# State space layer: no products with the zero state, the out projection ahead of a group's first gate, a chunk's heads in one block

**Profiler page.** One profiled execution on the slowest core, in us unless ns is written; L12 is line 12 of the kernel. 1 busy time (PEld: TensorE's weight loads), 2 busy tenths in 40 slices (PEclk: granted clock), 3 DMA queues, 4 the chain that ended last, 5 costly groups with the idle time before them and its releaser, 6 DMA issues.

```text
span 4080.8 us, 61636 instructions
## 1 busy us (share of the span) xinstructions
PE 3809.3 (93%) x18088; PEld 2768.1 (68%) x18088; DVE 2732.6 (67%) x5102; ACT 1686.5 (41%) x3555; POOL 1805.8 (44%) x1993
## 2 busy tenths in 40 slices
PE   7899899799999999979979998996999999999797
PEld 5444588577777777767754446874777777777586
DVE  4576455678777787764546754556778777787545
ACT  1344411355555555541214443114555555555412
POOL 2111444266555665643221124433666655665432
PEclk9767799899999999989987768998999999999899
DMA  4120111011010111001051301101111100110111
GB/s 104 31 49 27 34 48 40 24 37 35 29 27 25 31 36 28 23 26 57 24 116 27 61 15 33 48 32 34 27 37 31 31 21 25 36 34 18 52 39 36
DMA packets 84630, 151.95 MB, mean 37 GB/s; under 512 B 16488, under 2 KB 18616, under 8 KB 84432
## 3 DMA queue, kind: packets, MB, share of 16 engines
q1 hardware_dynamic: 80784, 142.23, 13.1%
q10 hardware_dynamic: 3648, 7.34, 0.7%
HBM read 119.37 MB, written 4.19 MB: 30 GB/s over the span
## 4 chain that ended last, share of the span: by engine, by line
PE 81%; issue 7%; DVE 4%; POOL 2%; DVEq 2%; ACT 1%; POOLq 1%; DMA 1%; SPq 1%; ACTq 0%; PEldq 0%; PEld 0%
PE banks L928 30%; PE banks L595 8%; PE banks L596 7%; PE banks L597 7%; PE banks L845 5%; PE banks L959 4%; PE banks L826 4%; PE banks L803 3%; PE banks L1020 2%; PE banks L1046 2%; PE banks L976 1%; PE banks L977 1%; PE banks L949 1%; PE banks L940 1%; DVEq L1690 1%
## 5 line engine op out<-in xcount | busy, mean ns | idle before, releaser
L1687 DVE SCALAR_TENSOR_TENSOR conv<-banks,cpar,conv 128x509 f32<-128x509 f32 (+2 forms) x576 | 428.1, 743 | 123.0 <-ACT conv L1247 106.0
L959 PEld LDWEIGHTS banks<-xdt,decay 128*128 128x128 f32 x2048 | 393.9, 193 | 65.8 <-DVE decay L1706 11.2
L1213 ACT ACTIVATE probs<-banks 128x1024 f32<-128x1024 f32 (+3 forms) x384 | 296.7, 809 | 328.9 <-PE banks L826 328.3
L1474 DVE TENSOR_TENSOR Y<-banks,Y 128x512 f32<-128x512 f32 x368 | 253.1, 691 | 164.3 <-PE banks L597 163.0
L595 PE MATMUL banks<-xhi,f_hi 128*128 128x512 f32 x800 | 325.8, 407 | 30.9 <-POOL f_lo L1891 16.6
L959 PE MATMUL banks<-xdt,decay 128*128 128x64 f32 x2048 | 342.0, 249 | 12.7 <-DVE decay L1706 9.3
L2012 POOL TENSOR_SCALAR_AFFINE_SELECT probs<-probs 128x256 f32<-128x256 f32 x256 | 103.8, 406 | 536.6 <-ACT probs L1213 536.2
L803 PE MATMUL banks<-stack_k,stack_q 48*128 48x512 f32 (+3 forms) x768 | 320.5, 500 | 13.8 <-DVE mx L1607 6.8
L1602 DVE CUSTOM_DVE_ANT_0 banks<-banks,mask_qk 128x128 f32<-128x128 f32 (+3 forms) x512 | 249.3, 500 | 117.7 <-PE banks L803 113.2
L596 PE MATMUL banks<-xhi,f_lo 128*128 128x512 f32 x800 | 320.8, 401 | 0.0
L597 PE MATMUL banks<-xlo,f_hi 128*128 128x512 f32 x800 | 320.6, 401 | 0.0
(11 more groups left out here) (229 smaller groups left out, 10402.1 us busy)
## 6 DMA issues: line engine op xcount, KB each, us to landing
m_raw<-in_w_mamba SPq DMA_DIRECT2D x224, 256.0 KB, 2.6
f_raw<-in_w_ffn SPq DMA_DIRECT2D x50, 768.0 KB, 4.6
x_next<-in_x SPq DMA_DIRECT2D x6, 1024.0 KB, 8.8
wqk_raw<-in_w_attn SPq DMA_DIRECT2D x8, 512.0 KB, 3.7
stack_q<-part_hi SPq DMA_DIRECT2D x64, 64.0 KB, 2.4
stack_k<-part_hi SPq DMA_DIRECT2D x64, 64.0 KB, 2.5
X<-in_x SPq DMA_DIRECT2D x4, 1024.0 KB, 6.5
out_y<-X ACTq DMA_DIRECT2D x4, 1024.0 KB, 5.1
```

Of the source, the lines that this page charges most:

```text
L959: r = pe.matmul(bank[7][:, h * MP:(h + 1) * MP], decay[:, h, :], xdt[:, h * MP:(h + 1) * MP], start=True, stop=True, skip_group_check=True)
L1213: act.activation(probs[n % 2][:, 2 * p:2 * p + 2, 0:w], banks[:, 2 * p:2 * p + 2, 0:w], ACT.Exp, scale=1.0 / HD ** 0.5).then_inc(exp_done[ ...
L1474: dve.tensor_tensor(Y[:, i, :], bank[6 + i % 2], Y[:, i, :], ALU.add).then_inc(f["dn_used"], 1)
L1687: r = dve.scalar_tensor_tensor(out=rest, in0=src[:, 0:HALF - lag], scalar=cpar[:, o:o + 1], in1=rest, op0=ALU.mult, op1=ALU.add)
```

**Old kernel.**

| | before |
| --- | --- |
| median of 3 runs | 4067.1 us (4065.34 to 4072.07) |
| the profiled execution, its own time | 4082.54 us |
| its span | 4080.8 us |
| granted TensorE clock, mean | 0.925 |
| busy: TensorE, weight load, VectorE, ScalarE, GpSimd | 93%, 68%, 67%, 41%, 44% |

**Computes.**

```python
proj = jnp.einsum('bld,pd->blp', hidden_states, in_proj_w)
gate = proj[..., :I]                      # I = 4096
hbc = proj[..., I:I + CONV_DIM]
dt = proj[..., -H:]
...                                       # conv: 4 taps along the sequence
xBC = jax.nn.silu(conv)
...                                       # x, Bm, Cm; dt_p = softplus(dt + dt_bias)
dA = jnp.exp(dt_p * A)
dtx = dt_p[..., None] * x
def step(state, inp):
    dA_t, dtx_t, B_t, C_t = inp
    state = state * dA_t[..., None, None] + dtx_t[..., None] * B_t[:, :, None, :]
    y_t = jnp.einsum('bhpn,bhn->bhp', state, C_t)
    return (state, y_t)
state0 = jnp.zeros((B, H, P, N), jnp.float32)
final_state, ys = lax.scan(step, state0, xs)
y = jnp.moveaxis(ys, 0, 1) + x * D[None, None, :, None]
...                                       # yn: root mean square norm of y over each group of 512
yn = yn * jax.nn.silu(gate)
out = jnp.einsum('bli,di->bld', yn, out_proj_w)
```

**Patch.**

- The first chunk of a group has no product with the state: the state is zero there. ScalarE doesn't scale it, VectorE adds the skip term straight to the heads' product, and instead of clearing the state and adding to it, it copies the first update.
- In a group's first chunk the out projection of the chunk before is issued ahead of the gate's product, and the turned result is split ahead of the convolution; in the other chunks its place stays.
- The eight heads are issued in one block behind the gate's twelve products.
- In the time steps' stage, the weights are loaded and split during the first feed-forward network, the norm's second half comes one projection earlier, and two operations of ScalarE and of VectorE change places.
- In attention, the last copies of stacked parts are issued by the DMA queue of SyncE instead of ScalarE, a part's q and k weights are split in one operation, and blocks of projections and maxima are spread in another order (four pieces to a block).

```diff
@@ TensorE, m_group @@
-                        pe.wait_ge(state_ready, it + 1)
-                        if c == 0:
-                            pe.wait_ge(inter_used, START + it)
-                        pe.matmul(bank[6][:], xbc[s][:, XT + 1, ck], state[:], start=True, stop=True
-                                  ).then_inc(inter_done, 1)
-
-                        bank_read(g, at, uses)
...
-                        heads = {4 + h: lambda h=h: head(it, h) for h in range(HPG)}
-                        early = {n - 8: turn for n, turn in turning.items()}
-                        wide(bank[at % 2][:], lambda k: xhi[:, k, tok], lambda k: xlo[:, k, tok],
-                             lambda k: wg_hi[:, k, :], lambda k: wg_lo[:, k, :], {"done": gate_done, **early, **heads})
-                        at += 1
-
-                        if not start:
+                        if c:
+                            pe.wait_ge(state_ready, sm + c)
+                            pe.matmul(bank[6][:], xbc[s][:, XT + 1, ck], state[:], start=True, stop=True
+                                      ).then_inc(inter_done, 1)
+
+                        def out_ahead():
                             if c == 1:
                                 pe.wait_ge(m_split, b * (MG * W_PER_G) + g * W_PER_G + W_PER_G)
                             pe.wait_ge(bc_ready, START + it + 1)
...
+                        if c == 0 and not start:
+                            out_ahead()
+
+                        bank_read(g, at, uses)
...
+                        early = {n - 8: turn for n, turn in turning.items()}
+                        wide(bank[at % 2][:], lambda k: xhi[:, k, tok], lambda k: xlo[:, k, tok],
+                             lambda k: wg_hi[:, k, :], lambda k: wg_lo[:, k, :], {"done": gate_done, **early})
+                        at += 1
+                        for h in range(HPG):
+                            head(it, h)
+
+                        if c:
+                            out_ahead()
+
                         if c < TT - 1:
-                            pe.wait_ge(inter_used, START + it + 1)
+                            pe.wait_ge(inter_used, START + sm + c)
@@ ScalarE, m_group @@
+                        if c == 0 and not start:
+                            turned_hi(it - 1)
                         while uses[at][0] == "proj":
...
-                        act.wait_ge(inter_done, START + it + 1)
...
+                        if c:
+                            act.wait_ge(inter_done, START + (b * MG + g) * (TT - 1) + c)
...
@@ VectorE, m_group @@
-                    held(dve, inter_done, START + (b * MG + g) * TT)
-                    dve.memset(state[:], 0.0).then_inc(state_ready, 1)
...
+                        if c == 0 and not start:
+                            turned_lo(it - 1)
+                            turned = True
...
+                        if c == 0:
+                            dve.wait_ge(intra_done, START + it + 1)
+                            dve.wait_ge(pool_x, START + it + 1)
+                            dve.tensor_tensor(yv[:], xd[:], bank[7], ALU.add).then_inc(y_ready, 1)
+                        else:
...
+                        if c == 0:
+                            dve.wait_ge(st_mm, START + sm + 1)
+                            dve.tensor_copy(state[:], bank[6]).then_inc(state_ready, 1)
@@ GpSimd, m_group @@
-                            pool.wait_ge(state_ready, it + 1)
-                            pool.wait_ge(inter_done, START + it + 1)
-                            pool.tensor_tensor(by_head(state[:]), by_head(state[:]), per_head(gt[:, ED, c, :]),
-                                               ALU.mult).then_inc(state_dec, 1)
+                            if c:
+                                pool.wait_ge(state_ready, sm + c)
+                                pool.wait_ge(inter_done, START + sm + c)
+                                pool.tensor_tensor(by_head(state[:]), by_head(state[:]), per_head(gt[:, ED, c, :]),
+                                                   ALU.mult).then_inc(state_dec, 1)
@@ TensorE, the time steps @@
-                    if ft == 2:
+                    if ft == 1:
                         norm_turn(b * 4 + 2, 2, half(1))
                         normed(b * 4 + 2, 1)
                         steps_in(1)
-                    if ft == 3:
+                    if ft == 2:
                         steps_turn(1)
@@ SyncE, end of the first feed-forward network @@
-                leave(sp, b, FFN0)
-                enter(sp, b, STEPS_DT)
-
+                enter(sp, b, FFN0)
                 for dst, src in ((wdt_raw[:], w_dt), (dtb[:], dt_bias), (alog[:], a_log), (dsk[:], d_skip)):
                     sp.dma_start(dst, src).then_inc(dt_w_in, 16)
-                leave(sp, b, STEPS_DT)
-
+                sp.dma_start(cpar[:], conv_par[0]).then_inc(cpar_in, 16)
...
+                for n in range(2):
+                    m_load(0, n, n, True)
+                leave(sp, b, FFN0)
+                enter(sp, b, STEPS_DT)
@@ GpSimd, first feed-forward network @@
+                if i == 0:
+                    held(pool, dt_w_in, (b + 1) * 64)
+                    split(wdt_hi[:], wdt_lo[:], wdt_raw[:]).then_inc(dt_w_ready, 1)
@@ order of attention @@
-            blocks_left = [("values", 3), (1, 0), ("values", 4), (1, 1), ("values", 5), ("values", 6), (1, 2), ("values", 7),
-                           (1, 3), (2, 0), (2, 1), (2, 2), (2, 3), (3, 0), (3, 1), (3, 2), (3, 3)]
+            blocks_left = [("values", 3), (1, 0), ("values", 4), (1, 1), ("values", 5), (1, 2), ("values", 6), (1, 3),
+                           ("values", 7), (2, 0), (2, 1), (2, 2), (2, 3), None, (3, 0), (3, 1), (3, 2), (3, 3)]
...
```

More of the change, by code:

```diff
@@ L158, in build @@
         with ExitStack() as s:
+            wdt_raw = sb("wdt_raw", [P, KT, MH], stack=s)
+            wdt_hi = sb("wdt_hi", [P, KT, MH], F32R, stack=s)
+            wdt_lo = sb("wdt_lo", [P, KT, MH], F32R, stack=s)
+            dtb = sb("dtb", [P, MH], stack=s)
+            alog = sb("alog", [P, MH], stack=s)
+            neg_a = sb("neg_a", [P, MH], stack=s)
+            dsk = sb("dsk", [P, MH], stack=s)
+        with ExitStack() as s:
             EC, WE, ED, DTH, AHI, ALO = range(6)
@@ L162, in build @@
             with ExitStack() as s2:
+                cpar = sb("cpar", [P, CT * (MK + 1) + XT], stack=s2)
                 m_raw = sb("m_raw", [P, 2, D], stack=s2)
@@ L301, in build @@
         MAIN_BANKS, FIRST_BANKS = (4, 5, 7), (4, 5, 7, 0, 1, 2, 3)
[L303 to L310, removed]
+        PER_BLOCK = 4
         def attention_order():
@@ L331, in attention_order @@
                 yield "values_out", i
-            blocks_left = [("values", 3), (1, 0), ("values", 4), (1, 1), ("values", 5), ("values", 6), (1, 2), ("values", 7),
-                           (1, 3), (2, 0), (2, 1), (2, 2), (2, 3), (3, 0), (3, 1), (3, 2), (3, 3)]
-            for at, (first, second) in enumerate(blocks_left):
+            blocks_left = [("values", 3), (1, 0), ("values", 4), (1, 1), ("values", 5), (1, 2), ("values", 6), (1, 3),
+                           ("values", 7), (2, 0), (2, 1), (2, 2), (2, 3), None, (3, 0), (3, 1), (3, 2), (3, 3)]
+            for block_ in blocks_left:
+                if block_ is None:
+                    yield "maxima", 0
+                    yield from some(2)
+                    yield "maxima_out", 0
+                    yield from some(AHEAD - 2)
+                    continue
+                first, second = block_
                 values = first == "values"
@@ L341, in attention_order @@
                     yield "proj_hi", first, second
[L342 to L352, removed]
+                count = min(PER_BLOCK, len(pieces) - (NQ - 1) * NP) if len(pieces) > (NQ - 1) * NP else 0
+                yield from some(min(count, 2))
                 yield ("values_out", second) if values else ("proj_lo", first, second)
-                yield from some(count - 2 if count > 2 else 0)
+                yield from some(count - min(count, 2))
             for t in range(NQ):
@@ L465, in stack @@
                 def stack(t):
-                    f = t // 2
+                    f, par = t // 2, t % 2
                     held(sp, part_hi_ready, b * 16 + 4 * f + 4)
@@ L471, in stack @@
                         held(sp, pv_done, b * (NQ * NS) + (t - 3) * NS)
-                    for n in range(QUAD * 6):
-                        copy_part(sp, t, n)
+                    for h in range(QUAD):
+                        src = slice(HD * (QUAD * par + h), HD * (QUAD * par + h + 1))
+                        for dst, which, parts in ((stack_q[f % 2], 0, (part_hi, part_hi, part_lo)),
+                                                  (stack_k[f % 2], 1, (part_hi, part_lo, part_hi))):
+                            for r, part in enumerate(parts):
+                                at = 64 * par + HD * r
```

(75 more changed lines are left out.)

13 lines of the change are left out of this document (removed).

**After the run.** Change in run time: -1.7%.

| | before | after |
| --- | --- | --- |
| median of 4 runs each | 4069.59 us (4065.34 to 4074.09) | 4000.11 us (3997.58 to 4009.78) |
| ratio, 95% interval | | 0.9834 (0.9813 to 0.9854) |
| span of the profiled execution | 4080.8 us | 3998.5 us |
| granted TensorE clock, mean | 0.925 | 0.933 |

The change takes 69.5 us off. The two profiled executions differ by 82.3 us, as that of before lies 13 us above its median; the granted clock differs from execution to execution, in attention above all.

A forecast was written before the change was run, and what follows sets the result against it. The prediction took TensorE to bound the state space stages. Its terms, 50 + 14 + 21 - 8 + 4 = 81 us off the 4069.59 us before, gave 3988 us, range 3950 to 4035 us.

The forecast's parts named there:

- TensorE sets the pace of the state space loop: State space stages: TensorE, busy 790.5 of 800 us, bounds the run, as long as VectorE does not become the limit.
- The block of heads gains 0.4 us a chunk, 50 us in all: State space loop: a head costs 0.17 to 0.19 us in one block, 0.23 us interleaved; 128 chunks gain about 50 us.
- a change between two kinds of product: Heads between wide products: part of an interleaved head's 0.23 us is switching product kinds, which a block pays once.
- Zero product 14 us: First chunk of each group: leaving out the zero state's product, 0.86 us, gains 14 us over sixteen first chunks.
- wait 21 us: Ahead of the first gate: the out projection fills TensorE's convolution waits, gaining 21 of 21.8 us in 14 waits.
- less 8 us: Group's next chunk: first chunk's heads end only some 3.7 us before its normed result is turned; 0.5 us per group lost.
- Earlier loads and weight split in the time steps' stage, 4 us: Time steps' stage: earlier loads and split save perhaps half of the 9.7 us at the phase barrier, 4 us.
- Attention: nothing: Attention: the new order was taken to gain nothing.

**Why the prediction held as a whole and missed in its largest term.**

- **TensorE sets the pace of the state space loop.** Right. It was busy for 790.5 of 800 us before and is for 797.5 of 800 us after, at a granted clock of 1.00, and the loop is 20.1 and 20.4 us shorter in the two sequences; VectorE did not become the limit (617.7 us busy of 800).
- **The main cause of the gain** is the loop over groups: 43.5 of the 69.5 us by the two traces, and with its changes alone the kernel took 45.6 us less than before (ratio 0.9888, 0.9852 to 0.9924). In it the largest single piece is the first chunk of a group. TensorE used to wait 1.6 us there for the convolution and to spend 0.86 us on a product with zeros; now the out projection, 2.8 us of work that had to be done anyway, stands in the wait. The chunk fell from 18.34 to 15.61 us, the next one gave 0.95 us back, so a middle group gains 1.9 us, and with the out projection alone put back a middle group took 3.3 us more than in the changed kernel (126.2 us against 122.9).
- **"The block of heads gains 0.4 us a chunk, 50 us in all."** This step failed. In chunks that wait for nothing the block gives nothing: from the state's product to the out projection it was 5.39 us and is 5.38 us. The prediction took a head in the block at 0.17 to 0.19 us; it takes 0.216 us, two passes of 0.108 us. The nearest row gave the right size: four transposes in 0.44 us, that is 0.11 us a pass and 0.22 us a head. The prediction took this as an upper bound and went below it, in part for a change between two kinds of product that a block would pay only once; 5.39 and 5.38 us show no such price. A pass of a head has only half of that row's columns, but columns are not what it pays for: with 128 columns a pass instead of 64 the block still took 1.73 us. What fits is the load of 128x128 weights that each pass needs; this is argued and not shown, as no run changed the weights themselves. The Trainium skill, "TensorE: Matmul & The Clock Gate", section "LDWEIGHTS (loading the stationary operand)", puts a weight load at its columns divided by 1.2, in ns, whatever its rows, 107 ns for 128; the 1.73 us for sixteen passes of 128 rows agree. Four transposes with 64 rows and 128 columns of weights don't: their four loads were over in 0.32 us, with steps of 0.06 us, and the measurement decides.
- **What the block did give** is 13 to 16 us by the traces, by a mechanism that the prediction did not name. With only the heads put back between the gate's products, the kernel took 4019.3 us (ratio 0.9861, 0.9825 to 0.9897, which overlaps that of the whole change) and middle groups were unchanged (123.0 and 122.9 us), but the loop and its end lost 8 us in each sequence. 4.5 us of these are longer idle time of TensorE, in the first group, the last one and behind it, where it waits for a head (0.74 and 1.72 us in the last group before) and the gate products behind that head, which need nothing from it, wait too. The rest goes with a lower granted clock, and 1.6 us of it, in one chunk of the last group, came and went between two sequences of one run with the heads in a block, so they can't be given to the heads.
- **"Zero product 14 us, wait 21 us, less 8 us: 27 us."** The size was right: 1.9 us in each of fourteen middle and last groups is 27 us. The parts were not independent, though. With the out projection put back behind and the zero product still left out, a group took 126.2 us, more than the 124.8 us before any change: the wait grew by what the product had filled, to 2.46 us, and then the granted clock fell to 0.50, the level of 1.2 GHz, for the gate's products, which took 4.61 instead of 2.79 us. So without the move, and with the heads in a block, leaving out the product cost 1.4 us a group where 0.86 us of gain were expected. The fall cost 1.8 us a time. The Trainium skill, "TensorE: Matmul & The Clock Gate", section "Part 1: The HAM clock gate (the "warmup" mystery)", says that the array's default is the lower clock and that activity lifts it; the fall to 0.50 behind idle time agrees.
- **What the second chunk gives back.** The prediction took 0.5 us per group for a normed result that comes late, since the first chunk's heads end shortly before the next chunk; it measured 0.95 us, and by another path. The normed result was ready 1.3 us ahead of its turning; TensorE waited instead for the gather that frees bank 3, for ScalarE's copy of x and for GpSimd's split of the out projection's weights. The late heads are in it all the same: each of the three engines had waited for their result (VectorE 1.82, ScalarE 1.80, GpSimd 5.68 us) and took up this work behind it. With the out projection put back, the second chunk returned to 14.28 us.
- **"Earlier loads and weight split in the time steps' stage, 4 us."** Too small. With only that stage changed the kernel took 23.6 us less (0.9942, 0.9921 to 0.9963). The waits of 4.8 us at the phase barrier and 3.1 us for the time steps' copy went entirely, 7.9 us per sequence or 15.8 us in all; the prediction halved the first and left out the second. Of the remaining 8 us 5 lie in the state space loop, whose code was unchanged, 3 of them in a chunk where the clock fell in one trace and not in the other.
- **"Attention: nothing."** Too small also. With attention alone changed the kernel took 16.7 us less (0.9959, 0.9937 to 0.9981). What in attention brings it was not isolated.
- **The sum.** 81 us were forecast and 69.5 measured. The block's 50 us were really 16 at most, and the 34 us too much were made up by two parts taken at 4 us together, which gave 40 us when run alone. The state space loop, the time steps and attention, each changed alone, sum to 86 us; their intervals, of 9 to 15 us each way, allow for the difference to 69.5 us. The total came near by errors that offset each other, which is luck.

**What to carry to other kernels.**

A run of small products, each with weights of its own, can be paced by something other than its columns, here by all signs by its weight loads: read its step from a row of passes with weights of the same rows and columns (128x128 took 0.108 us, 64x128 took 0.06), count passes first, and expect nothing from gathering them unless a load is left out. Put work that may wait behind work that can't, since an engine in order makes everything behind a wait pay for it. And before a useless product is taken away, ask what wait it fills: fill that wait first with work that is needed, or the gain turns into idle time and a lower clock. Last, when two traces differ in one chunk, look at its granted clock before giving the difference to the edit.

**What the runs showed of the hardware.**

- A pass of a float32 product with weights of 128x128 takes 0.108 us in a row of such passes whether it streams 64 or 128 columns; over 512 columns it takes 0.43 us.
- Transposes with weights of 64 rows and 128 columns that stream 64 columns follow each other in 0.06 us, those with 128 rows that stream 128 columns in 0.11 us.
- The change from float32 passes to a wide fp32r product and back costs so little that eight such changes in a chunk made no difference (5.39 and 5.38 us).
- Behind 1.6 us of idle time the granted clock stayed at 1.00; behind 2.46 us, at the same place in the kernel, it fell to 0.50 about a microsecond after work had begun again, and the wide products' step went from 0.23 to 0.43 us. Behind waits of 2.02 and 2.04 us at one place it fell in one execution and stayed in another.
- The same attention code ran at mean granted clocks of 0.74 and 0.80 in two executions and ended 9.4 us apart.
